# One kernel block for queries, keys and values in a gated cross-attention kernel; the clip test worked out beside the last chunk's values; the first three heads loaded inside that block

**Profiler page.** How to read it: one execution, slowest core, us unless ns; L and a number is a source line. 1 busy time by engine, 2 the same in 40 slices (tenths; PEclk the granted TensorE clock), 3 DMA queues, 4 the chain that set the end, 5 groups by cost and what they waited for, 6 DMA issues and landing times. The chain is left out here.

```text
span 3151.5 us, 52051 instructions
## 1 busy us (share of the span) xinstructions
PE 2997.5 (95%) x15462; PEld 1802.6 (57%) x15462; DVE 2210.8 (70%) x3027; ACT 1705.9 (54%) x3092; POOL 1868.7 (59%) x889
## 2 busy tenths in 40 slices
PE   6799979999999999999999999999969799999999
PEld 5678864444444444444444444444426577777777
DVE  8766657767666666767676767676746787777775
ACT  2222215767676776767676767676741344444443
POOL 4655645888888888888888888888863000000000
PEclk9999988999999999999999999999989799999999
DMA  4556663222122212221222122212149300000000
GB/s 158 202 200 216 211 216 90 56 60 59 44 57 60 59 44 57 60 59 43 58 60 59 42 59 60 59 41 60 42 114 294 134 14 25 24 21 27 27 27 27
DMA packets 139850, 254.62 MB, mean 81 GB/s; under 512 B 16946, under 2 KB 57970, under 8 KB 132596
## 3 DMA queue, kind: packets, MB, share of 16 engines
q1 hardware_dynamic: 139236, 249.40, 28.0%
q10 hardware_dynamic: 528, 4.19, 0.4%
HBM read 162.32 MB, written 91.23 MB: 80 GB/s over the span
## 5 line engine op out<-in xcount | busy, mean ns | idle before, releaser
L887 DVE TENSOR_REDUCE at_half_max<-ps 128x1 f32<-128x1024 f32 x1024 | 1207.8, 1221 | 544.0 <-PE ps L704 537.2
L635 POOL TENSOR_TENSOR at_gp_sum<-at_gp_sum,at_probT 128x1024 f32<-128x1024 f32 x512 | 1219.7, 2382 | 42.2
L827 ACT ACTIVATE at_probT<-ps 128x512 f32<-128x512 f32 x2048 | 1060.4, 602 | 223.4 <-PE ps L723 223.3
L704 PE MATMUL ps<-at_k_stack,at_q_stack 96*128 96x512 f32 x2048 | 701.3, 424 | 22.2 <-DMA at_k_stack<-kT_hi 18.2
L723 PE MATMUL ps<-at_q_stack,at_k_stack 98*128 98x512 f32 x2048 | 655.1, 401 | 1.6 <-ACT at_probT L827 1.4
L704 PEld LDWEIGHTS ps<-at_k_stack,at_q_stack 96*128 96x128 f32 x2048 | 342.6, 191 | 403.0 <-issue 210.5
L762 PE MATMUL ps<-at_probT,at_v_head 128*32 128x512 f32 x4096 | 492.5, 598 | 0.9 <-ACT at_probT L827 0.9
L630 POOL TENSOR_TENSOR at_gp_sum<-at_probT 128x1024 f32<-128x1024 f32 x128 | 306.1, 2391 | 300.6 <-ACT at_probT L827 300.6
L723 PEld LDWEIGHTS ps<-at_q_stack,at_k_stack 98*128 98x128 f32 x2048 | 385.6, 188 | 171.0 <-ACT at_probT L827 99.2
L1440 POOL TENSOR_TENSOR x_keep<-x_keep,b_half 128x2048 f32<-128x2048 f32 x8 | 37.4, 4678 | 554.2 <-DVE x_keep L1463 554.2
L1493 DVE SCALAR_TENSOR_TENSOR ff_acc<-ps,s_t,ff_acc 128x512 f32<-128x512 f32 x384 | 288.1, 750 | 22.5 <-ACT ff_acc L1413 2.5
(11 more groups left out here) (175 smaller groups left out, 3780.3 us busy)
## 6 DMA issues: line engine op xcount, KB each, us to landing
at_k_stack<-kT_hi SPq DMA_DIRECT2D x128, 256.0 KB, 5.0
kT_hi<-kv_k_hi SPq DMA_DIRECT2D x16, 1024.0 KB, 4.3
kT_lo<-kv_k_lo SPq DMA_DIRECT2D x16, 1024.0 KB, 6.5
v_heads<-kv_v_out SPq DMA_DIRECT2D x16, 1024.0 KB, 5.7
at_q_stack<-qT_hi SPq DMA_DIRECT2D x128, 128.0 KB, 3.4
at_k_stack<-kT_lo SPq DMA_DIRECT2D x64, 256.0 KB, 4.4
at_v_head<-v_heads SPq DMA_DIRECT2D x64, 256.0 KB, 5.1
kv_c_in<-in_ctx_dram SPq DMA_DIRECT2D x16, 768.0 KB, 7.1
```

Of the source, the lines that this page charges most:

```text
L635: pool.tensor_tensor(gp_sum[lane % 2][:, :, :], gp_sum[lane % 2][:, :, :], pairs[:, 2 * i + 2:2 * i + 4, :], ALU.add).then_inc(gp_added, 1)
L704: mm = pe.matmul(ps[:, n, :], q_stack[buf][0:PARTS, rows], k_stack[buf][0:PARTS, BANK * n:BANK * (n + 1)], start=True, stop=True)
L827: act.activation(probT[lane % 2][:, kv, :], src, ACT.Exp).then_inc(exp_done, 1)
L887: dve.tensor_reduce(dst, src, AX_X, ALU.max).then_inc(max_done, 1)
```

**Timings so far.**

- time, median of 3: 3155.41 us (3153.75 to 3159.8)
- the profiled execution: 3153.34 us, span 3151.5 us, mean granted TensorE clock 0.976
- TensorE matmul busy: 2997.5 us, 95% of the span
- VectorE / ScalarE / GpSimd busy: 70% / 54% / 59%
- DMA: 254.62 MB, mean 81 GB/s

**Reference program.**

```python
x = x + tanh(g_xattn) * attn(layernorm(x), ctx_768, Wq, bq, Wk, bk, Wv, bv, Wo, bo)   # x (4, 1024, 512), ctx (4, 2048, 384)
x = x + tanh(g_ffn) * ffn(layernorm(x), ...)                                          # 512 -> 2048 -> 512
def attn(query, key_value, ...):        # 16 heads of 32
    q = (query @ Wq + bq).reshape(B, Nq, H, D).transpose(0, 2, 1, 3)
    k = (key_value @ Wk + bk).reshape(B, Nkv, H, D).transpose(0, 2, 1, 3)
    v = (key_value @ Wv + bv).reshape(B, Nkv, H, D).transpose(0, 2, 1, 3)
    attn = clip(einsum('bhqd,bhkd->bhqk', q, k) * D ** -0.5, -10000.0, 10000.0)
    attn = softmax(attn, axis=-1)
    attn = where(any(isnan(attn)), 1.0 / Nkv, attn)
    return einsum('bhqk,bhkd->bqhd', attn, v).reshape(B, Nq, Cq) @ Wo + bo
```

**Patch.** The two projection blocks become one, `project_inputs`. It works through a fixed list of 24 items, two context chunks and then one x chunk, over and over, with the last two swapped so that a context chunk comes last. All engines' programs for it are written out without loops. All three weight matrices are loaded at its start; ScalarE rounds them and VectorE makes the rests (VectorE did both before). One of the two sets of output buffers lies where the raw weights were. The pass that summed `hi * 0` into `not_finite` is gone: the instruction that makes the lo part also gives the sum of its elements, and the test for values that are not finite looks at these sums. In the last item the bounds are reduced before the third tile of values and the path is picked before the fourth. The buffers of the first three heads are set aside for the whole block, their rows of ones are written in it, and their loads are issued ahead of the last three stores. `attend` no longer makes these loads, and it loads the codes of the first feed-forward weight (4 MB) from SyncE's queue once the last store of the block before has landed, instead of from ScalarE's queue at its start.

```diff
--- before.py
+++ after.py
-def project_queries(k, A, x, wq, bq, qT_d):
-    ...
-def project_keys_values(k, A, ctx_in, wk, bk, wv, bv, kT_d, v_d):
-    ...
+def project_inputs(k, A, H, x, wq, bq, qT_d, ctx_in, wk, bk, wv, bv, kT_d, v_d):
+    ...
+    items = [(True, i // 3) if i % 3 == 2 else (False, i // 3 * 2 + i % 3) for i in range(QS + CS)]
+    items[-2:] = items[:-3:-1]
+    ITEMS = len(items)
+    ...
+        out_buffers((ITEMS - 1) % 2)
+        with ExitStack() as first:
+            w = {n: k.sb(first, f"pi_w{n}", [P, kt_of[n], C]) for n in names}
+        out_buffers(ITEMS % 2)
+        ...
+            def store(j):
+                is_x, i = items[j]
+                chunks = (SQ if is_x else SK) // BANK
+                batch, chunk, par = i // chunks, i % chunks, j % 2
+                sp.wait_ge(hi_done, MT * (j + 1))
+                sp.wait_ge(left, outs_by[j + 1])
+                ...
+            def load_heads():
+                for i, last in ((0, where[False, SK // BANK - 1]), (1, where[True, SQ // BANK - 1])):
+                    assert last % 2 == i
+                    sp.wait_ge(stored[i], stored_by[last])
+                for n, (q, kk, v) in enumerate(zip(H["q_stack"], H["k_stack"], H["v_head"])):
+                    r = slice(D * n, D * (n + 1))
+                    for g in range(3):
+                        rows = slice(D * g, D * (g + 1))
+                        sp.dma_start(q[rows, :].bitcast(F32), qT_d[g // 2][r, :]).then_inc(H["qk_loaded"][n], 16)
+                        sp.dma_start(kk[rows, :].bitcast(F32), kT_d[g % 2][r, :]).then_inc(H["qk_loaded"][n], 16)
+                    sp.dma_start(v[:, :, :].rearrange("p t d -> p (t d)"),
+                                 v_d[n:n + 1].rearrange("h p n -> (h p) n")).then_inc(H["v_loaded"][n], 16)
+            load(0)
+            load_weight("k", wk)
+            load(1)
+            load_weight("v", wv)
+            for dst, src in ((k_bias, bk), (q_bias_raw, bq)):
+                sp.dma_start(dst[:, :], src.rearrange("(m p) -> p m", p=P),
+                             allow_slow_non_contiguous=True).then_inc(bias_in, 16)
+            sp.dma_start(v_bias[:, :], bv.partition_broadcast(P)).then_inc(bias_in, 16)
+            load(2)
+            load_weight("q", wq)
+            for j in range(3, ITEMS + 3):
+                if j < ITEMS and not items[j][0]:
+                    load(j)
+                if j + 1 < ITEMS and items[j + 1][0]:
+                    load(j + 1)
+                if j == ITEMS:
+                    load_heads()
+                store(j - 3)
+            sp.wait_ge(stored[ITEMS % 2], stored_by[ITEMS - 2])
+        ...
+            def project(j):
+                is_x, i = items[j]
+                par = j % 2
+                pe.wait_ge(thi_done, turned_by[j + 1])
+                pe.wait_ge(tlo_done, turned_by[j + 1])
+                n_out = outs_by[j]
+                for n in ("q",) if is_x else ("k", "v"):
+                    if i == 0:
+                        pe.wait_ge(w_rounded, names.index(n) + 1)
+                        pe.wait_ge(w_split, names.index(n) + 1)
+                    for m in range(MT):
+                        need(pe, left, n_out - 3)
+                        ...
+                        mm.then_inc(projected, 1)
+                        n_out += 1
+                        if j == ITEMS - 1 and (n, m) == ("v", MT - 2):
+                            turn_bounds()
+            pe.wait_ge(const, 10)
+            for j in range(ITEMS + 1):
+                if j < ITEMS:
+                    turn(j)
+                if j:
+                    project(j - 1)
+            ...
+            def round_weight(n):
+                act.wait_ge(w_in[n], 16)
+                act.activation(w_hi[n][:, :, :], w[n][:, :, :], ACT.Identity, scale=SCALE if n == "q" else 1.0) \
+                    .then_inc(w_rounded, 1)
+            for j in range(ITEMS + 1):
+                if j < ITEMS:
+                    need(act, projected, outs_by[j - 1] if j >= 2 else 0)
+                    for kt in range(tiles_of[j]):
+                        act.wait_ge(turned, turned_by[j] + kt + 1)
+                        act.activation(inT_hi[j % 2][:, kt, :], ps[:, kt, :], ACT.Identity).then_inc(thi_done, 1)
+                if j < 2:
+                    for n in names[:2] if j == 0 else names[2:]:
+                        round_weight(n)
+                if j + 1 < ITEMS and items[j + 1][0]:
+                    i = items[j + 1][1]
+                    act.wait_ge(const, 5)
+                    need(act, mv_done, TT * (i + 1))
+                    ...
+                if j:
+                    is_x, i = items[j - 1]
+                    par = (j - 1) % 2
+                    if j - 1 >= 2:
+                        act.wait_ge(stored[par], stored_by[j - 3])
+                        act.wait_ge(bound_done, 2 * MT * (j - 2))
+                    if j == 1:
+                        act.wait_ge(w_split, 2)
+                    if i == 0:
+                        act.wait_ge(bias_in, 48)
+                        need(act, bias_done, 1 if is_x else 0)
+                    bias = q_bias if is_x else k_bias
+                    for m in range(MT):
+                        act.wait_ge(projected, outs_by[j - 1] + m + 1)
+                        act.activation(out_hi[par][:, m, :], ps[:, 4 + m, :], ACT.Identity, bias=bias[:, m:m + 1]) \
+                            .then_inc(hi_done, 1)
+        ...
+            def normalise(i, t):
+                if t == 0:
+                ...
+            def parts(j):
+                is_x, i = items[j]
+                par, bias = j % 2, q_bias if is_x else k_bias
+                if j >= 2:
+                    dve.wait_ge(stored[par], stored_by[j - 2])
+                for m in range(MT):
+                    dve.wait_ge(hi_done, MT * j + m + 1)
+                    dve.scalar_tensor_tensor(out_lo[par][:, m, :], ps[:, 4 + m, :], bias[:, m:m + 1],
+                                             out_hi[par][:, m, :].bitcast(F32), ALU.add, ALU.subtract,
+                                             accum_out=lo_sums[:, MT * j + m:MT * j + m + 1]).then_inc(left, 1)
+                    if j + 2 < ITEMS and items[j + 2][0]:
+                        normalise(items[j + 2][1], m)
+                if is_x:
+                    return
+                for t in range(TT):
+                    if j == ITEMS - 1 and t == TT - 2:
+                        bound_ends()
+                    if j == ITEMS - 1 and t == TT - 1:
+                        pick_path()
+                    dve.wait_ge(projected, outs_by[j] + MT + t + 1)
+                    ...
+            def bound_ends():
+                dve.wait_ge(left, outs_by[ITEMS] - 2)
+                ...
+            for j in range(ITEMS + 1):
+                if j < ITEMS:
+                    need(dve, projected, outs_by[j - 1] if j >= 2 else 0)
+                    ...
+                if j < 2:
+                    for n in names[:2] if j == 0 else names[2:]:
+                        split_weight(n)
+                if j == 3:
+                    prepare_heads()
+                if j + 1 < ITEMS and items[j + 1][0]:
+                    statistics(items[j + 1][1])
+                if j:
+                    parts(j - 1)
+            ...
 def attend(...):
-                if (n := at(base, slot, 0, BUFS, N_HEADS)) is not None:
+                if (n := at(base, slot, 0, BUFS, N_HEADS)) is not None and not (isinstance(n, int) and n < BUFS):
@@ -677,12 +625,14 @@
-                sp.wait_ge(const, 3 + 2 * BUFS)
+            sp.wait_ge(H["inputs_stored"][1], H["last_stored"])
+            sp.dma_start(w1_codes[:, :, :], fc1_q.rearrange("(k p) n -> p k n", p=P)).then_inc(w1_loaded, 16)
@@ -805,7 +755,8 @@
-            pe.wait_ge(const, 3 + 2 * BUFS)
+            pe.wait_ge(const, 2)
+            pe.wait_ge(H["ones_done"], BUFS)
@@ -870,8 +821,6 @@
-            act.dma_start(w1_codes[:, :, :], fc1_q.rearrange("(k p) n -> p k n", p=P)).then_inc(w1_loaded, 16)
@@ -952,13 +901,7 @@
-            dve.wait_ge(const, 3)
-            for stack in k_stack:
-                ...
@@ -1577,22 +1520,31 @@
-        with ExitStack() as bounds:
-            A |= {name: k.sb(bounds, name, [P, BANK]) for name in ("q_sq_sum", "k_sq_sum", "not_finite")}
-            project_queries(k, A, x, wq, bq, qT_d)
-            project_keys_values(k, A, ctx_768, wk, bk, wv, bv, kT_d, v_d)
+        KEPT = (
+            ...
+        with ExitStack() as heads:
+            H = {"q_stack": [k.sb(heads, f"q_stack{i}", [P, SQ], F32R) for i in range(3)],
+                 "k_stack": [k.sb(heads, f"k_stack{i}", [P, SK], F32R) for i in range(3)],
+                 "v_head": [k.sb(heads, f"v_head{i}", [P, SK // P, D]) for i in range(3)]}
+        H |= {name: [k.sem(ctx, f"{name}{i}") for i in range(n)] for name, n in (
+            ...
+        spare = k.sb(ctx, "spare", [P, SPARE])
```

(171 more changed lines are left out.)

316 lines of the change are left out of this document (75 added, 241 removed).

**Estimate beforehand.** TensorE's projection work was taken to bound the time until first scores: 394 + 15 + 7 = 416 us, 61 us earlier. Less about 3 us for short waits, 58 us gained: 3097 us, range 3088 to 3112.

**After the run.** Faster: a run takes 1.5% less time than it did.

| | before | after |
|---|---|---|
| time, median | 3157.61 us (3153.75 to 3160.9) | 3107.8 us (3105.94 to 3112.01) |
| ratio after / before | | 0.9845, 95% interval 0.9828 to 0.9862 |
| the profiled execution, its span | 3153.34 us, 3151.5 us | 3112.01 us, 3110.2 us |
| last value matmul / first scores start at | 453.09 / 476.93 us | 416.93 / 429.69 us |
| mean granted TensorE clock | 0.976 | 0.980 |

The medians lie 49.8 us apart. In it the first scores start 47.2 us earlier. After that both kernels do the same work: the first 1670 us from the first scores on have TensorE busy for 1666.6 us (467.76 + 599.43 + 599.43) in the changed kernel and 1666.4 us in the kernel before.

What follows compares the result with a forecast made beforehand.

Steps and rivals of the forecast that it cites:

- A floor of 394 us for TensorE's work: Projections: sixteen context chunks at 18.15 us and eight x chunks at 13 us make 290 + 104 = 394 us.
- About 11 us from relieving VectorE in the queries: Query projection: spreading x among context chunks and dropping the `not_finite` pass gives VectorE slack, gaining about 11 us.
- About 22 us from the break between queries and keys: Between last query and first key matmul: 25 us with under 3 us of work, of which about 22 us go.
- About 15 us of idle time at the start: Block start: the 28.69 us before the first projection shortens, but weight preparation and first statistics leave about 15 us idle.
- the 3 us that the prediction took back for short waits: A few short waits on stores or squares reduce the gain by about 3 us, from 61 to 58 us.
- 7 us from the last value matmul to the first scores: Entry to attention: with heads and bounds ready, the 23 us wait before the first scores shrinks to 7 us.
- The rival on the other side: Stores behind two output buffer sets delay ScalarE 3 us in each of 24 chunks: 3165 us; slower overall had chance 0.02.

**Why the prediction was right, and where it was off.**

**The main cause.** The kernel got 49.8 us faster (3157.61 to 3107.8 us, ratio 0.9845, 0.9828 to 0.9862) because TensorE, which bounds the projections, lost most of its idle time in them. The waits that the profile names up to the last value matmul fell from 47.6 to 19.2 us; that matmul starts at 416.93 us instead of 453.09, and the first scores at 429.69 instead of 476.93. From 40 to 350 us TensorE is now busy without a break. Merging the blocks is not enough for that. With all x chunks in a row and an extra VectorE pass (the sum of `hi * 0` for `not_finite`) put back, in the same merged block, the kernel took 3158.59 us, and with either of the two alone 3131.94 and 3130.57 us, against 3107.8. The gain hangs on the mixed order together with the lighter VectorE.

**A floor of 394 us for TensorE's work, step right.** It counted 18.15 us for a context chunk and 13 us for an x chunk. The merged block runs slightly faster than that: 1190 matmuls in 250 us, which makes about 390 us for the 24 chunks with their 8 times 232 matmuls. What TensorE spent above it is accounted for in the next points.

**About 11 us from relieving VectorE in the queries, right in size, too simple in its reason.** The kernel before with only the pass for `not_finite` left out took 3143.1 us against 3155.0 beside it, 11.9 us less. But the prediction took slack from a mean. In the merged block VectorE is busy for 132 of 250 us, and yet one more pass cost 22.8 us. VectorE must empty a PSUM bank in each 2.1 us that TensorE takes to fill one; with the pass a round took 2.9 us where an x chunk was normalised beside a context chunk. Part of this was the normalisation itself, whose mean went from 744 to 1465 ns: it ended 0.28 to 0.29 us behind GpSimd's sum. The Trainium skill, in SBUF — State Buffer, section "SBUF: two separate sides", says that VectorE in a two-port mode and GpSimd lock a shared pair of ports for a whole instruction, so that the loser blocks entirely. The trace agrees with that in these end times, and in the 0.55 us that the same normalisation took elsewhere; no run took GpSimd's sum away.

**About 22 us from the break between queries and keys, right as far as the trace shows.** No wait on a load or a block's end is left in the middle. The largest one before, 14.2 us for the first context chunk, whose load was issued only when the last stores of the queries had landed, is gone. No run put the break back by itself.

**About 15 us of idle time at the start, right; the slow stretches behind a wait were left out.** Measured were 6.3 + 1.3 + 7.7 = 15.3 us. Not in the sum were stretches at half speed. The twelve value matmuls behind the wait of 7.68 us took 5.2 us instead of 2.8, at a granted clock of 0.50 (1.2 GHz). The first two chunks' transposes took 2.8 us each instead of 1.47, and the first key matmuls lost 0.7 us; the profile gives 1.00 as the granted clock there, but in the kernel before the same transposes took 2.82 us at 0.50. Another 1.7 us went the same way behind a wait of 2.6 us for the last x chunk. That is about 7.5 us in all. That wait of 2.6 us stands where only one context chunk lies between two x chunks, so that the last one is normalised behind another x chunk's outputs. With 1.4 us for the bounds it makes 4.0 us, against the 3 us that the prediction took back for short waits. So 390 + 15.3 + 7.5 + 4.0 = 417 us, where the value matmuls did end, and not 394 + 15 = 409.

**7 us from the last value matmul to the first scores, too small: it was 12.8.** The prediction took the wait before the first scores for the load of the heads and left out what else stood there. With the heads' loads put back into the attention block the kernel took only 6.2 us more (3114.03 us). With the last chunk's three stores issued after the first scores, the kernel took 3100.46 us, 7.3 us less, and the gap fell to 6.6 us: 2.1 us of it had been SyncE issuing stores before the block could end, and 4.1 us came from 3 MB of stores on the DMA engines while TensorE entered the new block. The first packet on the profile's instruction queues came 4.5 us after the block's beginning with the stores on their way, and 1.4 to 1.8 us after it without them. That TensorE waited for such packets is argued and not shown.
**The rival on the other side, stores that hold up ScalarE for 3 us in each of 24 chunks and bring 3165 us, did not happen.** DMA was busy for 0.68 of the stretch, and the one such wait that the profile names, 2.4 us of ScalarE in the last chunk, held up no matmul. (Added to the forecast of 3097 us, its 72 us would give 3169.)

The sum was 416 us for the first scores and 3097 us for the kernel; 429.69 and 3107.8 were measured. Two steps missed: the last term was 7 us and measured 12.8, and the half-speed stretches, about 7.5 us, had no term at all. A floor 4 us too high hid a part of it.

**What to carry to other kernels.**

When blocks are merged to keep one engine fed, look at the order inside the new block: side work should be ready well before the bounding engine needs it. Here the mixed order had the normalised x ready 5 us ahead; with the x chunks in a row TensorE waited for it up to 3.9 us, and the kernel was 24 us slower. Judge a helper engine's slack by the longest round between two of its deadlines, not by its busy share: VectorE was 53% busy, and one more pass of 0.86 us a tile still held TensorE up. Before a new block begins, ask what DMA is doing at that moment: stores that nobody waits for are better issued after the first work of the next block (7 us here).

**What was not expected of the hardware.**

- Entering the attention block took TensorE 9.0 us from the block's beginning to its first matmul while 3 MB of stores were on their way, and 4.9 us with DMA nearly empty. No semaphore that the profile knows accounts for either.
- One and the same VectorE instruction on 128x512 floats took 0.55 to 1.53 us. Where it took 1.52 us it had begun during GpSimd's sum, and it ended 0.28 us after that sum did.
- Issuing small loads has a price in SyncE's queue: the two bias loads of 2 KB and the broadcast of the third bias kept SyncE from 3.42 to 8.55 us (0.76, 1.97 and 2.31 us), and the query weights, which ScalarE's first output waited for, were issued only at 9.07 us.
